# Every tenth group of edges picked by matmul, with ScalarE making some of the one-hots

## The edit

A picked group comes every ten steps instead of eleven, and the first one sooner, because the table is split in 7 steps instead of 14. The blocks of a picked group are spread over all ten steps. The PSUM bank into which rows are picked becomes two banks, and the two banks of the regular product become one. Of the 49 one-hots of a picked group, ScalarE makes 8 (blocks 3, 9, ..., 45) in two passes, `relu(1 - abs(id - src))`, from an int16 copy of the sources that it spreads itself.

```diff
-GAP = 11
+GAP = 10
+HOT_BY_ACT = range(3, 49, 6)
-    SPLIT_STEPS = 2 * LTURNS
+    SPLIT_STEPS = LTURNS
     PICKED = range(SPLIT_STEPS + GAP, LOOPED, GAP)
...
-                if g - (GAP - 1) + a * (GAP - 1) // NT == step]
+                if g - (GAP - 1) + a * GAP // NT == step]
...
+        src_16 = t_buf[:, NPS, GE // 2:GE].bitcast(I16)
...
-        z_bank = [ps[:, 2 + 2 * b, :] for b in range(2)]
-        pick_bank = ps[:, 3, :]
+        z_bank = ps[:, 2, :]
+        pick_bank = [ps[:, 3 + b, :] for b in range(2)]
...
             def product(n):
...
-                    wait(pe, q_saved, r - 1)
-                    pe.matmul(z_bank[r % 2][:, 0:edges], wT[:, 1, :], t_buf[:, n % NPS, 0:edges], start=True, stop=False)
+                    wait(pe, q_saved, r)
+                    pe.matmul(z_bank[:, 0:edges], wT[:, 1, :], t_buf[:, n % NPS, 0:edges], start=True, stop=False)
...
             def pick_rows(order, j, a):
                 if a == 0:
-                    wait(pe, picked_saved, j)
-                pe.wait_ge(node_hot_ready, order + 1)
+                    wait(pe, picked_saved, j - 1)
+                if a in HOT_BY_ACT:
+                    pe.wait_ge(node_hot_act, matched_by_act(order) + 1)
+                else:
+                    pe.wait_ge(node_hot_dve, matched_by_dve(order) + 1)
...
+            def spread_sources_16(j):
+                wait(act, node_far, matched_by_act(j * NT))
+                rows = src_all.rearrange("p (g k) -> p k g", k=K)
+                act.activation(src_16.rearrange("p (k g) -> p k g", k=K), rows, ACT.Copy).then_inc(src_16_ready, 1)
+
+            def match_nodes(order, j, a):
+                if a not in HOT_BY_ACT:
+                    return
+                i = matched_by_act(order)
+                act.wait_ge(src_16_ready, j + 1)
+                if i == 0:
+                    act.wait_ge(abs_out, 16)
+                wait(act, node_hot_used, order - RING + 1)
+                line = node_hot[order % RING]
+                act.activation(line, src_16, ACT.Abs, bias=node_id[:, a:a + 1], scale=-1.0).then_inc(node_far, 1)
+                act.wait_ge(node_far, i + 1)
+                act.activation(line, line, ACT.Relu, bias=1.0, scale=-1.0).then_inc(node_hot_act, 1)
...
             for n in range(GROUPS):
                 if n + 1 < GROUPS:
                     keep_eT(n + 1)
+                for block_next in blocks_of(n + 1):
+                    match_nodes(*block_next)
                 fetch_rows(n, 0)
                 keep_z(n)
                 fetch_rows(n, 1)
-                if n < SPLIT_STEPS and n % 2 == 1:
-                    split_high(n // 2)
+                if n < SPLIT_STEPS:
+                    split_high(n)
                 for j, g in enumerate(PICKED):
                     if n == g - GAP - 3:
                         spread_sources(j)
+                    if n == g - GAP - 1:
+                        spread_sources_16(j)
...
-                if n < SPLIT_STEPS and n % 2 == 0:
-                    split_low(n // 2)
+                if n < SPLIT_STEPS:
+                    split_low(n)
```

More of the change, by code:

```diff
@@ L106, in regular_to, with matched_by_act, matched_by_dve @@
         return n - picked_to(n)
+    def matched_by_act(order):
+        j, a = divmod(order, NT)
+        return j * len(HOT_BY_ACT) + sum(1 for b in HOT_BY_ACT if b < a)
+    def matched_by_dve(order):
+        return order - matched_by_act(order)
     REGULAR_GROUPS = [n for n in range(GROUPS) if n not in PICKED]
@@ L316, in gnn_kernel @@
         src_ready = sem("src_ready")
-        node_hot_ready = sem("node_hot_ready")
+        src_16_ready = sem("src_16_ready")
+        node_hot_dve = sem("node_hot_dve")
+        node_hot_act = sem("node_hot_act")
+        node_far = sem("node_far")
         abs_out = sem("abs_out")
@@ L482, in load_sources @@
                 wait(sp, src_ready, j)
+                wait(sp, src_16_ready, j)
                 sp.dma_start(src_all, src[n * GE:(n + 1) * GE].partition_broadcast(P)).then_inc(src_row_in, 16)
@@ L832, in product @@
                 if n in PICKED:
-                    pe.matmul(pick_bank[:, 0:edges], wT[:, 1, :], t_buf[:, n % NPS, 0:edges], start=False, stop=True).then_inc(q_ready, 1)
+                    pe.matmul(pick_bank[PICKED.index(n) % 2][:, 0:edges], wT[:, 1, :], t_buf[:, n % NPS, 0:edges], start=False, stop=True).then_inc(q_ready, 1)
                 else:
                     r = regular_to(n)
-                    wait(pe, q_saved, r - 1)
-                    pe.matmul(z_bank[r % 2][:, 0:edges], wT[:, 1, :], t_buf[:, n % NPS, 0:edges], start=True, stop=False)
+                    wait(pe, q_saved, r)
+                    pe.matmul(z_bank[:, 0:edges], wT[:, 1, :], t_buf[:, n % NPS, 0:edges], start=True, stop=False)
             def add_gathered(n):
@@ L856, in add_gathered @@
                         gathered = act_rows[0:rows, fa % 2, :]
-                    last = pe.matmul(z_bank[r % 2][:, k * rows:(k + 1) * rows], gathered, ident[0:rows, 0:rows],
+                    last = pe.matmul(z_bank[:, k * rows:(k + 1) * rows], gathered, ident[0:rows, 0:rows],
                                      start=False, stop=(k == K - 1), is_transpose=True)
@@ L868, in pick_rows @@
                     pe.wait_ge(high_ready, LTURNS)
-                pe.matmul(pick_bank, p_high[:, a, :], node_hot[order % RING], start=(a == 0), stop=False)
-                last = pe.matmul(pick_bank, p_low[:, a, :], node_hot[order % RING], start=False, stop=False)
+                pe.matmul(pick_bank[j % 2], p_high[:, a, :], node_hot[order % RING], start=(a == 0), stop=False)
+                last = pe.matmul(pick_bank[j % 2], p_low[:, a, :], node_hot[order % RING], start=False, stop=False)
                 last.then_inc(node_hot_used, 1)
@@ L1046, in keep_z @@
                 wait(act, z_counted, n - EB + 1)
-                bank, saved = (pick_bank, picked_saved) if n in PICKED else (z_bank[regular_to(n) % 2], q_saved)
+                bank, saved = (pick_bank[PICKED.index(n) % 2], picked_saved) if n in PICKED else (z_bank, q_saved)
                 act.activation(z_buf[:, n % EB, 0:edges], bank[:, 0:edges], ACT.Identity, bias=vecs[:, 5:6]).then_inc(saved, 1)
@@ L1052, in spread_sources @@
                 act.wait_ge(src_row_in, 16 * (j + 1))
-                wait(act, node_hot_ready, (j - 1) * NT)
-                act.activation(src_bank[j % 2].rearrange("p (k g) -> p k g", k=K), src_all.rearrange("p (g k) -> p k g", k=K), ACT.Copy).then_inc(src_ready, 1)
+                wait(act, node_hot_dve, matched_by_dve((j - 1) * NT))
+                rows = src_all.rearrange("p (g k) -> p k g", k=K)
+                act.activation(src_bank[j % 2].rearrange("p (k g) -> p k g", k=K), rows, ACT.Copy).then_inc(src_ready, 1)
+            def spread_sources_16(j):
+                wait(act, node_far, matched_by_act(j * NT))
+                rows = src_all.rearrange("p (g k) -> p k g", k=K)
+                act.activation(src_16.rearrange("p (k g) -> p k g", k=K), rows, ACT.Copy).then_inc(src_16_ready, 1)
[11 more added lines that the diff above has]
+                act.activation(line, line, ACT.Relu, bias=1.0, scale=-1.0).then_inc(node_hot_act, 1)
             def split_high(i):
@@ L1236, in match_nodes @@
                 wait(dve, node_hot_used, order - RING + 1)
-                dve.tensor_scalar(node_hot[order % RING], src_bank[j % 2], node_id[:, a:a + 1], None, ALU.is_equal).then_inc(node_hot_ready, 1)
+                dve.tensor_scalar(node_hot[order % RING], src_bank[j % 2], node_id[:, a:a + 1], None, ALU.is_equal).then_inc(node_hot_dve, 1)
             def split_low(i):
```

## What the kernel has to compute

```python
e = concat([h[src], edge_attr], 1) @ w1.T + b1        # 200000 x 128
e = elu(batchnorm(e, bn1_w, bn1_b))
s = segment_sum(e, dst);  cnt = segment_sum(1, dst)
agg = s / maximum(cnt, 1)[:, None]
out = x + elu(batchnorm(concat([h, agg], 1) @ w2.T + b2, bn2_w, bn2_b))
```

## Baseline

| | |
|---|---|
| median of three runs | 2336.09 us (2331.03 to 2337.69) |
| profiled execution | 2331.66 us, span 2329.8 us |
| TensorE busy | 2077.4 us, 89% |
| VectorE busy | 1961.4 us, 84% |
| ScalarE busy | 849.4 us, 36% |
| GpSimd busy | 1609.6 us, 69% |
| chain that ended last | GpSimd 56%, issue 20%, TensorE 16% |
| indirect gathers (L684) | 1407, 1338.8 us busy, 439.1 us idle before them |

### One profiled run, no edit

How to read it: one execution, slowest core, us unless ns; L and a number is a source line. 1 busy time by engine, 2 the same in 40 slices (tenths; PEclk the granted TensorE clock), 3 DMA queues, 4 the chain that set the end, 5 groups by cost and what they waited for, 6 DMA issues and landing times.

```text
span 2329.8 us, 54378 instructions
## 1 busy us (share of the span) xinstructions
PE 2077.4 (89%) x13765; PEld 1500.3 (64%) x13765; DVE 1961.4 (84%) x3807; ACT 849.4 (36%) x1301; POOL 1609.6 (69%) x1663
## 2 busy tenths in 40 slices
PE   6689999989889899998999898999886799999996
PEld 5456666666666566666666666666664688888873
DVE  6489898889988898898999888989875688888886
ACT  5322322323223333333333333322222455555554
POOL 5777777777777777777777777777777455555543
PEclk9799999999999999999999999999997899999997
DMA  7545555555555555555555555555554777777741
GB/s 203 171 157 185 180 176 172 180 173 189 172 180 168 180 185 170 179 181 167 190 175 180 170 180 179 173 181 181 168 174 145 247 249 249 248 245 249 240 152 56
DMA packets 180192, 431.03 MB, mean 185 GB/s; under 512 B 38859, under 2 KB 68171, under 8 KB 179960
## 3 DMA queue, kind: packets, MB, share of 16 engines
q1 hardware_dynamic: 132088, 335.39, 42.0%
q0 software_dynamic: 45024, 92.20, 14.1%
q10 hardware_dynamic: 2848, 0.92, 0.2%
HBM read 318.71 MB, written 109.66 MB: 184 GB/s over the span
## 4 chain that ended last, share of the span: by engine, by line
POOL 56%; issue 20%; PE 16%; DVEq 2%; DMA 2%; DVE 2%; ACT 1%; ACTq 0%; POOLq 0%; SPq 0%
POOL edge_buf L684 54%; PE ps L906 6%; PE ps L917 5%; DMA edge_buf<-p_table,src_idx 2%; DVEq L1344 2%; PE ps L927 1%; POOL edge_buf L719 1%; PE ps L981 1%; PE ps L869 1%; PE ps L870 1%; DVE agg L1348 0%; PE ps L982 0%; PE ps L857 0%; PE ps L837 0%; DVE one_hot L1269 0%
## 5 line engine op out<-in xcount | busy, mean ns | idle before, releaser
L684 POOL DMA_INDIRECT edge_buf<-p_table,src_idx x1407 | 1338.8, 952 | 439.1 <-issue 423.4
L1048 ACT ACTIVATE edge_buf<-ps,vecs 128x512 f32<-128x512 f32 x391 | 269.1, 688 | 1164.8 <-PE ps L857 1113.4
L1237 DVE TENSOR_SCALAR node_hot_a<-ps,node_id 128x512 fp32r<-128x512 f32 x607 | 425.5, 744 | 14.6 <-PE ps L870 11.3
L1237 DVE TENSOR_SCALAR node_hot_c<-ps,node_id 128x512 fp32r<-128x512 f32 x606 | 424.8, 744 | 14.9 <-PE ps L870 14.6
L857 PEld LDWEIGHTS ps<-ident,edge_buf 128*128 128x128 f32 x1417 | 171.3, 144 | 383.3 <-DMA edge_buf<-p_table,src_idx 277.2
L837 PE MATMUL ps<-edge_buf,wT 128*128 128x512 f32 x716 | 406.0, 650 | 0.0
L719 POOL TENSOR_SCALAR edge_buf<-edge_buf,bn_k 128x1024 f32<-128x1024 f32 x196 | 234.0, 1195 | 211.2 <-PE ps L906 195.7
L1227 DVE BATCH_NORM_STATS2 stats<-edge_buf 128x6 f32<-128x512 f32 x384 | 263.4, 686 | 126.9 <-ACT edge_buf L1048 121.4
L857 PE MATMUL ps<-ident,edge_buf 128*128 128x128 f32 x1417 | 228.0, 284 | 147.4 <-DMA edge_buf<-p_table,src_idx 146.6
L1237 DVE TENSOR_SCALAR node_hot_b<-ps,node_id 128x512 fp32r<-128x512 f32 x404 | 287.9, 744 | 17.0 <-PE ps L870 16.1
L1105 ACT ACTIVATE edge_buf<-ps,minus_one 128x1024 f32<-128x1024 f32 x196 | 218.1, 1113 | 196.6 <-PE ps L906 196.6
(11 more groups left out here) (118 smaller groups left out, 2376.9 us busy)
## 6 DMA issues: line engine op xcount, KB each, us to landing
edge_buf<-in_edge_attr SPq DMA_DIRECT2D x130, 768.0 KB
z_edges<-edge_buf SPq DMA_DIRECT2D x130, 768.0 KB
edge_buf<-z_edges SPq DMA_DIRECT2D x130, 768.0 KB, 4.3
win_rows<-p_table SPq DMA_DIRECT2D x1920, 0.5 KB
edge_buf<-p_table,src_idx POOLq DMA_INDIRECT x1407
edge_buf<-p_table ACTq DMA_DIRECT2D x1280, 0.5 KB
w_all<-in_src SPq DMA_DIRECT2D x33, 256.0 KB
p_table<-x_sb SPq DMA_DIRECT2D x7, 448.0 KB, 2.8
```

Of the source, the lines that this page charges most:

```text
L684: pool.indirect_dma_start(out=g_buf[0:rows, r % U, k * C:(k + 1) * C], out_offset=None, in_=p_dram[:, :], in_offset=bass.IndirectOffsetOnA ...
L1048: act.activation(z_buf[:, n % EB, 0:edges], bank[:, 0:edges], ACT.Identity, bias=vecs[:, 5:6]).then_inc(saved, 1)
L1237: dve.tensor_scalar(node_hot[order % RING], src_bank[j % 2], node_id[:, a:a + 1], None, ALU.is_equal).then_inc(node_hot_ready, 1)
```

## Forecast, written ahead of the run

The prediction took GpSimd's back-to-back gathers to bound the gather stage; 16 fewer at 1.25 us take 20 us off, with TensorE's added work just fitting. It forecast 2317 us, range 2309 to 2330.

## Measured

Faster: a run takes 1.1% less time than it did.

The changed kernel takes 2309.07 us (median of four runs, 2302.57 to 2310.94) against 2334.4 us before (also four, 2331.03 to 2337.69): the ratio is 0.989, with a 95% interval of 0.9875 to 0.9905. That is 25.3 us, where the prediction had 19; the time lies at the fast edge of its range, 2309 to 2330. The profiled execution, 2302.57 us, is the fastest of the four, so differences of the two traces are some us larger than that of the medians.

What follows compares the result with a forecast made beforehand.

Steps and rivals of the forecast that it cites:

- GpSimd sets the pace, a gather costs 1.25 us, and 16 fewer are 20 us.: Gather stage: GpSimd's indirect gathers run back to back; 37 picked groups instead of 33 spare four gathers each, 20 us.
- TensorE's 43.0 us per ten groups just fit into GpSimd's 44.2 us.: Gather stage: TensorE's work for ten groups with all 49 picking pairs, 43.0 us, stays barely under GpSimd's 44.2 us.
- The second pick bank takes away a wait, the single product bank does not show.: Gather stage, TensorE: the 1.66 us wait for the saved picked group goes; ScalarE's 0.69 us product save stays hidden.
- ScalarE's one-hots fit, at most 0.69 us per pass, and VectorE gets slack.: Gather stage: ScalarE, mostly waiting, takes two passes per one-hot, under one block per step; VectorE makes 41 instead of 49.
- TensorE might also wait for ScalarE, the ten groups take 45.5 us and the kernel 2364.: Gather stage, slower case: late one-hots or product save cost TensorE some 2.5 us per ten groups; slower overall 0.10.

## Afterwards

### Why the prediction was right on the gathers and short on the whole

The kernel gained 25.3 us (ratio 0.989, interval 0.9875 to 0.9905), where 19 were predicted. The main cause is the number of gathers: 16 fewer, at 1.25 us each on GpSimd, the engine that sets the pace of the gather stage, are 20.0 us. The other part, about 5 us, came from the later stage that sums by target, whose loop became quicker although its code is the same; moving VectorE's instructions alone gave the same quicker loop.

- **"GpSimd sets the pace, a gather costs 1.25 us, and 16 fewer are 20 us."** Right. After the change GpSimd issued 958 gathers from 400 to 1600 us, the same number as before. The count alone gives the length of the stage: with a picked group every ten steps in the old kernel and nothing else changed (12 fewer gathers) the summing stage began 14.9 us earlier, and with the whole change but the old eleven steps (12 gathers more than with ten) 15.9 us later than with the whole change. With the whole change (16 fewer) it began 23.0 us earlier, of which 21.1 us were there at the last gather; the rest came behind it, where GpSimd waited 6.18 us for the statistics of the last rows instead of 7.99.
- **"TensorE's 43.0 us per ten groups just fit into GpSimd's 44.2 us."** Right: its busy share rose from 0.915 to 386.33 of 400 us, the predicted 97%, and GpSimd was not held up.
- **"The second pick bank takes away a wait, the single product bank does not show."** Both true and both without effect. With the old banks in the changed kernel, TensorE waited 28.0 us for the picked save again in 1200 us, but 27 us less for gathered rows (18.5 instead of 45.7 us), and the summing stage began 0.02 us apart. A wait of an engine that is not the bottleneck was only exchanged for another.
- **"ScalarE's one-hots fit, at most 0.69 us per pass, and VectorE gets slack."** They fit, at 0.716 and 0.632 us. VectorE was busy 347.65 of 400 us, hardly less than the 351.56 before; with all one-hots on it, it was at 383.31, and still the gather stage became only 1.9 us longer.
- **"TensorE might also wait for ScalarE, the ten groups take 45.5 us and the kernel 2364."** That did not come about: no picking matmul waited for a one-hot, and no run was near it.
- **The step that failed** was one that the prediction never wrote down: that 20 us off the gather stage are 20 us off the kernel, so that all later stages count for nothing in the sum. In the traces they were 6.0 us shorter. The loop of the summing stage, in code that is the same, went from 13.655 to 13.449 us per turn; over 27 turns that can be followed in both traces it took 363.10 us instead of 368.65, 5.55 us less. In the kernel before, TensorE's weight loads waited for GpSimd's lines 29 times in 390 us there; in the changed one the chain through the stage was TensorE alone. Moving VectorE's instructions by 33 places in the kernel before, with empty instructions and nothing else, gave the quick turn (13.447 us) and 2325.21 us against 2329.7 (ratio 0.9977, 0.9967 to 0.9986); moving ScalarE's by 80 gave the slow turn (13.653 us) and no gain (1.0006). So a move of VectorE's stream is enough to change the speed of this loop. The change moves that stream too, as VectorE makes fewer one-hots. That this is what quickened the loop in the changed kernel was not tried there; it is inferred from the equal turn and from the same stall: VectorE waits once per turn for its own issue, 0.30 us before and with ScalarE's stream moved, 0.19 us after the change and with VectorE's moved. Why the stall depends on the place is open.

The two terms, 20.0 us and 5.55 us, make 25.6 against 25.3 measured. With eleven steps and the rest of the change (4 fewer gathers, 5.0 us, and the quick loop) they make 10.6, measured 11.1. Two kernels with the slow loop gained less than their gathers: with the ten steps alone 10.5 us instead of 15.0, and with all one-hots on VectorE 16.9 instead of 20.0 (the interval of the latter's ratio, 0.9909 to 0.9942, reaches 20.0 us). Their traces lose 2 to 3 us behind the start of the summing stage against the kernel before, in its first 24 lines, which took 57.33 and 57.81 us instead of 54.94; why, stays open, and so does the rest of the difference.

### What to carry to other kernels

Where one engine issues back to back and waits for nothing else, count its instructions: the gather stage followed their number to about 3 us in all these kernels, whatever was done to banks and to the shares of other engines, which stayed at or below 97%; what happens beyond that was not tried. Then look at what the change does to code that it does not touch: the turn of a later loop changed by 1.5% when instructions were put far ahead of it, so compare the time per turn of later loops in the two traces before crediting the idea.

### What the runs showed of the hardware

The same loop ran at two speeds, steady within a run: 13.447 to 13.451 us per turn in four kernels and 13.647 to 13.663 us in four others, and the only change between one pair of them was 33 empty VectorE instructions more than 1600 us earlier. With the shorter turn VectorE's wait for its own issue, once per turn, is 0.19 us, with the longer one 0.28 to 0.30 us. Which places give which, and why, is not shown.

The Trainium skill, in "Runtime: NRT & Kernel Launch", section "Instruction fetch mechanics", says that a taken branch to an instruction outside the window held on the chip forces a fetch, and so a stall. The trace shows no such fetch in each turn: from 1900 to 2200 us, some 22 turns, the DMA queues of the kernel before show only this for instructions, and the changed kernel the same two packets:

```profile
q14 instruction: 2, 0.02, 0.0%
```

The cause of the stall stays open; that an insertion far ahead of the loop changes it is measured.

TensorE held a granted clock of 0.99 in the stretch from 800 to 1200 us before and after, the level of 2.4 GHz; its busy time went from 365.88 to 386.33 us of 400.
